# First attention of a two-layer block: the odd probability tile of each pair scaled by ScalarE instead of VectorE

## The edit

VectorE's `sum_inverse` keeps the reciprocal and loses the scaling of the odd tile. ScalarE gets that scaling as a copy with a factor, `scaled_prob(p)`, which waits for the reciprocal of the pair and raises the same semaphore `a_scaledv`. It stands behind `prob(p)`, and behind the copies that followed `prob(p)` in ScalarE's order in pairs 0, 1, 2, 4 and 6. GpSimd's scaling of the even tile and TensorE's order stay.

```diff
@@ ScalarE
+            def scaled_prob(p):
+                act.wait_ge(a_rinv, p + 1)
+                t = 2 * p + 1
+                pr = probs[:, t % (2 * TPB), 0:NK]
+                nc.scalar.activation(pr, pr, ACT.Copy, scale=rinv[:, t:t + 1]).then_inc(a_scaledv, 1)
...
             turned0(2)
+            scaled_prob(0)
             prob(1)
             turned0(3)
+            scaled_prob(1)
             prob(2)
             act.wait_ge(p_v, 4)
             nc.scalar.copy(v0r, ps[:, 7, :].rearrange("p (b d) -> p b d", b=B)).then_inc(p_ve, 1)
             prob_copies(0)
+            scaled_prob(2)
             turned0(4)
             prob(3)
+            scaled_prob(3)
             turned0(5)
             prob(4)
             prob_copies(1)
+            scaled_prob(4)
             turned0(6)
             prob(5)
+            scaled_prob(5)
             turned0(7)
             prob(6)
             prob_copies(2)
+            scaled_prob(6)
             prob(7)
+            scaled_prob(7)
             prob_copies(3)
@@ VectorE, def sum_inverse(p)
                 nc.vector.reciprocal(rinv[:, pair], rsum[:, pair]).then_inc(a_rinv, 1)
-                dve.wait_ge(a_rinv, p + 1)
-                t = 2 * p + 1
-                pr = probs[:, t % (2 * TPB), 0:NK]
-                nc.vector.tensor_scalar(pr, pr, rinv[:, t:t + 1], None, ALU.mult).then_inc(a_scaledv, 1)
```

## The program it belongs to

```python
def _L0_xattn_ref(query, key, Wq, Wk, Wv):
    Q = jnp.einsum('bsd,ed->bse', query, Wq)
    K = jnp.einsum('bsd,ed->bse', key, Wk)
    V = jnp.einsum('bsd,ed->bse', key, Wv)
    alpha = jnp.einsum('bqd,bkd->bqk', Q, K)
    alpha = jax.nn.softmax(alpha, axis=2)
    return jnp.einsum('bqk,bkd->bqd', alpha, V)
...
x = x + _L0_xattn_ref(_layernorm(x), ctx, Wq, Wk, Wv)
x = x + _L0_ffn_ref(_layernorm(x), ...)          # quantised to 8 bits, scale from the maximum of its input
x = x + _L1_xattn_ref(_layernorm(x), ctx, ctx, mask, ...)
x = x + _L1_ffn_ref(_layernorm(x), ...)
```

## The kernel as it stood

| | us |
|---|---|
| time, median of 3 runs (lowest, highest) | 260.15 (259.51, 260.44) |
| the profiled execution's own time | 258.92 |
| its span in the profile | 256.9 |
| busy in the span: TensorE, VectorE, ScalarE, GpSimd | 237.8, 181.8, 159.2, 75.2 |
| busy from 27 to 42 us (15 us): TensorE, VectorE, ScalarE, GpSimd | 14.20, 13.85, 7.26, 12.59 |

### Profiler output for the unedited kernel

One profiled execution on the slowest core, in us unless ns is written; L12 is line 12 of the kernel. 1 busy time (PEld: TensorE's weight loads), 2 busy tenths in 40 slices (PEclk: granted clock), 3 DMA queues, 4 the chain that ended last, 5 costly groups with the idle time before them and its releaser, 6 DMA issues.

```text
span 256.9 us, 4630 instructions
## 1 busy us (share of the span) xinstructions
PE 237.8 (93%) x1702; PEld 150.9 (59%) x1707; DVE 181.8 (71%) x342; ACT 159.2 (62%) x263; POOL 75.2 (29%) x115
## 2 busy tenths in 40 slices
PE   5899999878987979989999999999999999999994
PEld 2586776634433456453564375267468778878883
DVE  0779899889997888989699998986932612324035
ACT  1256545597216978977986797798673666352420
POOL 4434788561003023200903900920540100000000
PEclk9999999999999999999999999999999999999999
DMA  6999692000000000000000000000000000200204
GB/s 209 351 384 220 170 281 98 0 3 0 4 0 0 0 0 3 0 3 0 4 0 0 3 0 4 0 3 0 0 3 1 0 0 0 84 0 4 81 0 163
DMA packets 11872, 13.32 MB, mean 52 GB/s; under 512 B 2788, under 2 KB 10852, under 8 KB 11620
## 3 DMA queue, kind: packets, MB, share of 16 engines
q1 hardware_dynamic: 11852, 13.05, 16.8%
HBM read 10.95 MB, written 2.10 MB: 51 GB/s over the span
## 4 chain that ended last, share of the span: by engine, by line
PE 54%; DVE 18%; issue 3%; POOL 2%; ACT 2%; DVEq 0%; POOLq 0%
PE ps L890 18%; DVE big L1630 6%; PE ps L975 5%; DVE big L1706 5%; PE ps L765 4%; PE ps L798 4%; PE ps L829 4%; PE ps L742 4%; PE ps L720 4%; PE ps L810 2%; DVE st L319 1%; DVE x_sb L1678 1%; PE ps L780 1%; PE ps L352 1%; PE ps L818 1%
## 5 line engine op out<-in xcount | busy, mean ns | idle before, releaser
L1706 DVE SCALAR_TENSOR_TENSOR big<-big,mask 128x1024 f32<-128x1024 f32 x40 | 49.6, 1299 | 0.0
L1200 ACT ACTIVATE big<-ps,shift_c 128x1024 f32<-128x1024 f32 x40 | 42.8, 1113 | 6.2 <-PE ps L765 5.2
L1184 ACT ACTIVATE big<-ps,b1e 128x512 fp8e4<-128x512 f32 x32 | 21.9, 686 | 27.9 <-PE ps L890 27.9
L1428 POOL TENSOR_TENSOR x_sb<-x_sb,borow 128x256 f32<-128x256 f32 x16 | 19.5, 1251 | 36.4 <-DVE big L1706 36.4
L890 PE MATMUL ps<-big_r,w1eh 128*128 128x512 f32 x96 | 26.6, 399 | 0.2 <-issue 0.2
L1820 DVE TENSOR_TENSOR big<-ps,big 128x256 f16<-128x256 f32 x16 | 6.8, 424 | 21.1 <-PE ps L975 20.3
L765 PE MATMUL ps<-r,kz 32*128 32x512 f32 x128 | 21.1, 640 | 0.0
L1630 DVE TENSOR_SCALAR_CACHE_REDUCE big<-ps,b1i 128x1024 f32<-128x1024 f32 (+1 forms) x17 | 19.6, 1221 | 0.5 <-PE ps L670 0.5
L890 PEld LDWEIGHTS ps<-big_r,w1eh 128*128 128x128 f32 x96 | 17.5, 188 | 4.2 <-issue 0.6
L332 POOL TENSOR_TENSOR nmean<-st,minus 128x4 f32<-128x4 f32 x12 | 3.4, 285 | 50.2 <-DVE st L319 50.2
L670 PE MATMUL ps<-r 128*128 128x512 bf16 x62 | 15.8, 381 | 2.5 <-DVE big L1630 2.0
(11 more groups left out here) (191 smaller groups left out, 464.4 us busy)
## 6 DMA issues: line engine op xcount, KB each, us to landing
x_sb<-x SPq DMA_DIRECT2D x4, 512.0 KB, 6.6
big<-w SPq DMA_DIRECT2D x2, 1024.0 KB, 9.8
out<-r SPq DMA_DIRECT2D x3, 512.0 KB, 2.9
big<-maskT SPq DMA_DIRECT2D x1, 1024.0 KB, 11.8
big<-w_1T SPq DMA_DIRECT2D x1, 1024.0 KB, 6.5
w1e_sb<-w_1T SPq DMA_DIRECT2D x1, 1024.0 KB, 7.8
big<-maskT SPq DMA_DIRECT2D x4, 208.0 KB
wq_sb<-wq1T SPq DMA_DIRECT2D x1, 512.0 KB
```

Source lines behind the costliest of these rows:

```text
L1184: nc.scalar.activation(h8[:, blk % 2, m, :], ps[:, relu_bank(m, blk), :], ACT.Relu, bias=b1e[:, m:m + 1], saturate=False).then_inc(f_h8, 1)
L1200: nc.scalar.activation(es[:, u], ps[:, 2 * (u % 2):2 * (u % 2) + 2, :], ACT.Exp, scale=HD ** -0.5, bias=shift_c[:]).then_inc(t_exp, 1)
L1428: nc.gpsimd.tensor_tensor(x_sb[:, t, :], x_sb[:, t, :], borow[:], ALU.add).then_inc(x_bo, 1)
L1706: nc.vector.scalar_tensor_tensor(out=es[:, u], in0=es[:, u], scalar=CAP, in1=mask[:, 1 if u < 2 else 0, TB * blk:TB * (blk + 1)].unsqueeze ...
```

## Expected

The prediction took TensorE to bound the first attention from 23 to 47 us, with GpSimd's queue as second limit: 0.23 + 0.48 = 0.71 us comes through, 260.15 - 0.7 = 259.45, say 259.5 us, between 258.9 and 260.3 us.

## Timing with the edit

The changed kernel took 258.41 us, median of 6 runs (257.75 to 258.73). The kernel before, with three more runs beside it, took 259.74 us (258.99 to 260.44).

A forecast was written before the change was run, and what follows sets the result against it.

The forecast's parts named there:

- TensorE bounds the stretch: First attention, 23 to 47 us: TensorE runs almost without a gap, so its waits for additions can be won, not 2 us.
- TensorE's two waits for the additions: TensorE idles for VectorE's additions, 0.48 us at 30.86 and 0.32 us at 37.34; 0.80 us can be won.
- GpSimd's queue is a second limit: GpSimd's last norm waited only 0.23 us; its queue moves by about 0.48 us, so 0.71 us reaches the quantised layer.
- ScalarE has room: ScalarE gets eight operations of about 0.49 us and has idle time behind most pairs.
- the first two pairs are turned 0.1 us late: TensorE's turn of the first two pairs is allowed 0.1 us of delay, which a later wait absorbs.
- From 260.15 us down: Whole kernel: starting time 260.15 us less 0.7 us gives 259.45, say 259.5 us.
- faster by over 0.3%: Whole kernel: outcome of a time lower by over 0.3%, given a chance of 0.41.
- no clear change: Whole kernel: outcome of a time within 0.3%, given a chance of 0.48.
- The way to a slower kernel: ScalarE, in order, delays copies and exponentials by 0.1 us a pair: 260.15 + 0.8 = about 261.0 us; slower 0.11.

## Afterwards

### Why the prediction had the direction and its place, but not the size

The main cause of the result: eight scalings stood in VectorE's queue in front of the additions to x and of the row maxima, and cost VectorE about 0.34 us each; TensorE, otherwise full, waited for those additions. The gain is counted in the traces from TensorE's turn of x for the fifth pair of tiles, as no engine waits for a load from there on. From there TensorE got 0.68 + 0.22 + 0.24 = 1.14 us back at its first products of the second, third and fourth block, and the quantised layer started 1.14 us earlier. With a reduction of the same length put on VectorE behind each reciprocal, and ScalarE still scaling the odd tiles, 1.02 us of it were lost again.

- *TensorE bounds the stretch and loses time only where it waits for the additions, so the gain is its waits and not VectorE's 2 us.* Right, and not all of the waits went. About 2.7 us (8 x 0.34, an estimate) left VectorE's queue and 1.14 us came through. The second product is still released by an addition: it starts 0.16 us behind its end, by estimate 0.26 us later than TensorE could. In front of this addition VectorE's conversion of the mask, which now began 0.15 us behind a GpSimd instruction and not 0.07 us ahead of it, took 1.01 us in place of 0.67 us. That this is why the wait stayed follows from VectorE's order; no run takes it away.
- *TensorE's two waits for the additions, 0.48 + 0.32 us, by the idle time that the profile puts in brackets before the first products of the second and third block.* Mis-sized. The first gave 0.68 us, not 0.48: from start to start the product stood 1.12 us behind the turn of x ahead of it, and 0.53 us after, so 0.59 us went there and 0.09 us between the fifth and the seventh turn; the bracket counts only idle time behind a modelled end. The second gave 0.22 us, not 0.32. A third of 0.17 us by its bracket was left out and gave 0.24 us. The Trainium skill's page "Perfetto Trace Analysis", section "Tensor Engine Instruction (MATMUL, LD_WEIGHTS)", says that the profiler estimates a matmul's end from its size and a delay and does not observe it; the rows fit that, 0.48 us in the bracket against 0.59 us by the starts.
- *GpSimd's queue is a second limit: its last norm waited only 0.23 us, the queue moves by the 0.48 us of the first wait, and so only 0.23 + 0.48 = 0.71 us come through to the quantised layer.* This step failed, and the forecast was built on it. It took the last pair's reciprocal, where GpSimd's queue starts, to move by the first wait alone. Counted from the fifth pair's turn, the reciprocal moved by 0.99 us (39.58 - 23.12 against 39.15 - 23.68), so with the same 0.23 us some 1.22 us could have come through. GpSimd's last norm came 1.14 us earlier and still waited 0.27 us for VectorE's statistics, against 0.23 us before.
- *ScalarE has room; the first two pairs are turned 0.1 us late and a later wait absorbs it.* Right in kind, and the delay was larger: the first two turns of probabilities came 0.15 and 0.28 us later than before, counted from the first scores. A wait of TensorE in front of the fifth pair's turn, 0.40 us of which went (1.55 us from the scores ahead to the turn before, 1.15 us after), took that up. With the odd tiles left unscaled the way from the fifth pair's turn to the quantised layer was the same 27.23 us, so ScalarE's scalings cost nothing from there on.
- *From 260.15 us down.* That median of three runs was high: with three more it was 259.74 us. Of the 1.09 us between the 259.5 us forecast and the 258.41 us measured, 0.41 us is this start, which is chance, and 0.68 us the gain, forecast 0.65 us and 1.33 us by the two medians (1.2 us by the ratio). The forecast gave "faster by over 0.3%", which came, a chance of 0.41, less than the 0.48 for no clear change.
- *The way to a slower kernel, 261.0 us by delays of 0.1 us a pair on ScalarE.* It did not occur: ScalarE's scaling took 0.43 us, and counted from the fifth pair's turn none of TensorE's later turns came later than before.

Not settled: how much is won ahead of the fifth pair. There VectorE waits for weight loads when an execution starts early (1.08 us in one, with the first scores at 12.20 us) and not when it starts late (13.62 us). Where it waited, and in the kernel before, the fifth pair's turn came 3.68 us behind the start of the reduction that needs these weights, with and without scalings on VectorE, so in those executions the scalings made no difference to this distance.

### What to carry to other kernels

An operation on a nearly full engine costs its whole distance in the queue, with the wait for its own predecessor: measure from the start of the operation ahead to the start of the one behind, with and without it. What it gives back is at most the sum of the waits of the engine that bounds the stage, each read from start to start, and a second limit must be moved by all that moves the start of its own queue. An instruction that starts earlier can meet another engine's and take longer, as the mask conversion here. Where loads gate the opening of a stage, compare from the first point behind them.

### What the runs showed of the hardware

GpSimd's scaling of the even tile took 0.78 to 0.81 us in seven of eight pairs of the kernel before, where VectorE's scaling of the odd tile ran beside it, and 0.68 us in the seventh pair, where VectorE's had ended before. Once ScalarE scaled the odd tiles it took 0.68 to 0.70 us; with a reduction on VectorE in the same place it stayed there, 0.68 to 0.70 us. The Trainium skill's page "SBUF — State Buffer", section "Who interferes with whom", says that `tensor_scalar` on VectorE can take the port pair that it shares with GpSimd, and that on trn2 `tensor_reduce` never contends for it. The three traces fit that; that the ports are the reason, no run here shows by itself.

The opening of the kernel differs by execution: TensorE's key projection, the same eight matmuls, took 3.52 us in the profile before and 4.37 us after, while the granted clock read 1.00 in both stretches. The timelines:

```profile
4.95 3.52 PE L435 MATMUL ps<-ctx_sb,r 128*128 128x308 f32 x8 [0.32 <-DMA r<-wk0T]
```

```profile
4.80 4.37 PE L435 MATMUL ps<-ctx_sb,r 128*128 128x308 f32 x8 [0.17 <-DMA r<-wk0T]
```

With its start 0.15 us earlier, that puts the whole stage 0.7 us later in the profile after (first scores at 13.62 against 12.91 us). So the spans, 256.9 and 256.2 us, understate what the stage itself became shorter, 1.29 us from the first scores to the first conversions. Why the matmuls took longer is open.
